# Early heads paired across row groups, and the value batches and turned reciprocals reordered, in a fused attention and mixture-of-experts kernel

**Profiler page.** One profiled execution on the slowest core, in us unless ns is written; L12 is line 12 of the kernel. 1 busy time (PEld: TensorE's weight loads), 2 busy tenths in 40 slices (PEclk: granted clock), 3 DMA queues, 4 the chain that ended last, 5 costly groups with the idle time before them and its releaser, 6 DMA issues.

```text
span 35.1 us, 760 instructions; the slowest of 8 cores (34.2 to 35.1 us)
## 1 busy us (share of the span) xinstructions
PE 30.7 (87%) x269; PEld 23.3 (66%) x269; DVE 21.9 (62%) x73; ACT 16.4 (47%) x50; POOL 7.8 (22%) x29
## 2 busy tenths in 40 slices
PE   0999969989599999899999989999999999999300
PEld 0333067874566544676677769999999999999100
DVE  0000626593999999994770371588898988983300
ACT  0096003140999999999983003880167426000000
POOL 3894060000797687000000006200000000000000
DMA  0039976789999999897200000000000000000020
GB/s 0 0 76 353 138 102 90 207 256 339 307 347 347 347 337 337 268 357 286 119 0 0 0 0 0 0 0 0 9 0 0 0 19 0 0 0 0 0 64 11
DMA packets 1587, 4.14 MB, mean 118 GB/s; under 512 B 176, under 2 KB 1200, under 8 KB 1200
## 3 DMA queue, kind: packets, MB, share of 16 engines
q1 hardware_dynamic: 1296, 3.84, 37.9%
q10 hardware_dynamic: 288, 0.26, 2.1%
HBM read 4.03 MB, written 0.07 MB: 117 GB/s over the span
## 4 chain that ended last, share of the span: by engine, by line
PE 54%; DVE 19%; ACT 10%; DMA 8%; issue 2%; DVEq 0%
PE ps L367 10%; PE ps L413 10%; PE ps L377 10%; DMA x_sb<-in_x 8%; ACT prob L443 8%; DVE minus_masked L515 8%; PE ps L264 4%; PE ps L244 4%; DVE minus_top L523 3%; PE ps L270 3%; DVE q_placed L508 2%; DVE probT L529 2%; PE ps L297 2%; PE ps L360 1%; ACT probT L449 1%
## 5 line engine op out<-in xcount | busy, mean ns | idle before, releaser
L264 PE MATMUL ps<-ident,prob 128*128 128x128 f32 x32 | 5.2, 286 | 0.2
L282 PE MATMUL ps<-const-bfloat16-1.0 128*32 128x512 bf16 x10 | 4.3, 578 | 0.8 <-PEq L659 0.8
L264 PEld LDWEIGHTS ps<-ident,prob 128*128 128x128 f32 x32 | 3.3, 140 | 2.6 <-ACT prob L439 1.3
L367 PE MATMUL ps<-x1cT,wu_sb 128*128 128x128 f32 x32 | 4.1, 278 | 0.0
L377 PE MATMUL ps<-x2T,wg_sb 128*128 128x128 f32 x32 | 4.1, 275 | 0.0
L475 ACT ACTIVATE gate<-ps 128x512 f32<-128x512 f32 x4 | 2.4, 597 | 3.5 <-PE ps L377 3.5
L439 ACT ACTIVATE prob<-minus_masked,minus_top 128x256 f32<-128x256 f32 x8 | 3.9, 495 | 0.0
L367 PEld LDWEIGHTS ps<-x1cT,wu_sb 128*128 128x128 f32 x32 | 3.8, 192 | 0.0
L377 PEld LDWEIGHTS ps<-x2T,wg_sb 128*128 128x128 f32 x32 | 3.8, 192 | 0.0
L443 ACT ACTIVATE prob<-ps,minus_top 128x256 f32<-128x256 f32 x8 | 3.7, 477 | 0.1
L413 PE MATMUL ps<-wd_sb,hid 128*128 128x128 f32 x32 | 3.8, 276 | 0.0
(11 more groups left out here) (107 smaller groups left out, 45.3 us busy)
## 6 DMA issues: line engine op xcount, KB each, us to landing
wu_sb<-in_wuT SPq DMA_DIRECT2D x1, 1088.0 KB, 8.3
wg_sb<-in_wgT SPq DMA_DIRECT2D x1, 1088.0 KB, 11.3
wd_sb<-in_wdT SPq DMA_DIRECT2D x1, 1088.0 KB, 14.0
k_in<-in_kpack ACTq DMA_DIRECT2D x1, 192.0 KB, 3.2
mask_sb<-in_mask SPq DMA_DIRECT2D x1, 128.0 KB, 4.0
o_in<-in_opack SPq DMA_DIRECT2D x1, 80.0 KB, 5.0
row_sb<-in_rows SPq DMA_DIRECT2D x1, 80.0 KB, 6.1
q_in<-in_qpack SPq DMA_DIRECT2D x1, 66.0 KB, 3.0
```

What stands on the lines that cost most here:

```text
L264: last = nc.tensor.transpose(t_place(j, i)[:, c, :], prob[:, j, i, c * P:(c + 1) * P], ident[:, :])
L282: nc.tensor.matmul(ps[0:ROWS, bank, :], ones[:, 0:ROWS], ones, start=True, stop=True, skip_group_check=True)
L367: last = nc.tensor.matmul(ps[:, UP_BANK[k], i * P:(i + 1) * P], wu_sb[:, n * P:(n + 1) * P], x1cT[:, :], start=True, stop=True)
```

**Starting point.**

| | before |
|---|---|
| time, median of 3 runs | 36.78 us (36.7 to 38.18) |
| the profiled execution's own time | 36.83 us |
| its span, slowest core (all cores) | 35.1 us (34.2 to 35.1) |
| TensorE busy | 30.7 us (87%) |
| VectorE busy | 21.9 us (62%) |
| ScalarE busy | 16.4 us (47%) |
| chain that ended last | PE 54%, DVE 19%, ACT 10%, DMA 8% |
| TensorE's granted clock, every stretch and core | 1.00 |
| TensorE busy between 17.40 and 19.50 us | 2.08 of 2.10 us |

**Task.**

```python
def reference(x, ctx, mask, ...):                     # x, ctx (4, 256, 128); 16 heads of 8
    x = x + xattn(layernorm(x), ctx, ctx, mask, ...)
    return x + ffn(layernorm(x), ...)

def xattn(query, key, value, mask, w_q, w_k, w_v, w_o, b_o):
    Q, K, V = split_heads(query @ w_q.T), split_heads(key @ w_k.T), split_heads(value @ w_v.T)
    scores = where(mask == 0, -1e9, einsum('bhqd,bhkd->bhqk', Q, K) / sqrt(8))
    out = einsum('bhqk,bhkd->bhqd', softmax(scores), V)
    return out.transpose(0, 2, 1, 3).reshape(b, s, 128) @ w_o.T + b_o

def ffn(x, ...):   # 32 experts of width 64: sigmoid scores, the best 2 of 4 groups, the best 8 experts
    outs = einsum('eti,ehi->eth', silu(x @ wg_e.T) * (x @ wu_e.T), wd_e)
    return sum of the 8 chosen outs, weighted, + shared expert(x)
```

**Change tried.** The eight early heads (places 0 and 1) are paired across row groups rather than within one, so pairs 0 and 1 together hold place 0 of all four row groups. The first value batch needs only these two pairs and goes between the turnings of pairs 3 and 4; a stand-in matmul that stood there is left out. The turning of the reciprocals goes behind the third value batch. Pairs 4, 5 and 6 are turned into banks 1, 2 and 3, no more 0, 1 and 2, the output's bank is 0, and three more banks are renamed to suit. Each of the first three turnings now waits for one more maximum, since its bank holds the scores of two heads of different pairs.

```diff
-X_BANK, Z_BANK, O_BANK, L_BANK = 0, 1, 3, 6
-UP_BANK = (4, 5, 7, 2)
+O_BANK, Z_BANK, X_BANK, L_BANK = 0, 1, 2, 6
+UP_BANK = (4, 5, 7, 3)
...
-PAIR_HEADS = [[(r, 0), (r, 1)] for r in range(RG)] + [[(r, s), (r + 1, s)] for r in (0, 2) for s in (2, 3)]
-TURN_BANK = (0, 1, 2, 3, 0, 1, 2)
+PAIR_HEADS = [[(r, s), (r + 1, s)] for s in (0, 1) for r in (0, 2)] + [[(r, s), (r + 1, s)] for r in (0, 2) for s in (2, 3)]
+TURN_BANK = (0, 1, 2, 3, 1, 2, 3)
...
             def early_values(s):
                 for c in range(KC):
                     for r in range(RG):
-                        head_values(r, s, c)
+                        head_values(2 * s + r // 2, r % 2, c)
...
+            pe.wait_ge(top_ready, 5)
             turn(0)
...
+            pe.wait_ge(top_ready, 6)
             turn(1)
...
+            pe.wait_ge(top_ready, 7)
             turn(2)
             pe.wait_ge(top_ready, 8)
             keep_awake(1, 3)
             turn(3)
-            pe.wait_ge(*copied(0))
-            keep_awake(1, 0)
+            pe.wait_ge(*copied(1))
+            early_values(0)
             turn(4)
             pe.wait_ge(*copied(2))
             pe.wait_ge(*copied(3))
-            early_values(0)
             early_values(1)
             turn(5)
             turn(6)
...
-            pe.wait_ge(zinv_ready, 1)
-            nc.tensor.transpose(ps[:, Z_BANK, 0:P], zwide[:, :, :].rearrange("q h d -> q (h d)"), ident[:, :]).then_inc(zT_ps, 1)
             pe.wait_ge(*copied(6))
             for c in range(KC):
                 for r in range(RG):
                     head_values(4 + r // 2 * 2, r % 2, c)
+            pe.wait_ge(zinv_ready, 1)
+            nc.tensor.transpose(ps[:, Z_BANK, 0:P], zwide[:, :, :].rearrange("q h d -> q (h d)"), ident[:, :]).then_inc(zT_ps, 1)
...
-                    dve.wait_ge(s_ready, j + 1)
+                    dve.wait_ge(s_ready, PAIR_HEADS[j][i][0] + 1)
```

**Estimate beforehand.** Where the change acts, VectorE and then ScalarE were taken to bound the kernel, with TensorE only behind them. +0.14 - 0.10, about 0.05 us, gave a forecast of 36.8 us, no change, range 36.4 to 37.1 us.

**Outcome.** New time over old: 1.0075, so slower.

The changed kernel took 37.07 us where the kernel before took 36.83 us, medians of 20 runs each. Some runs of either kernel were in a slower state (38.0 to 38.4 us), which the medians include and the ratio leaves out: 1.0075, with a 95% interval of 1.0045 to 1.0105. By that ratio about 0.28 us are lost (0.0075 x 36.83), and it is the number to go by.

What follows compares the result with a forecast made beforehand.

Steps and rivals of the forecast that it cites:

- The wait of the first turning: First turning, bank 0: must wait for the fifth masked maximum, so copy, late maximum and exponentials come 0.14 us later.
- The earlier first value batch: First value batch ahead of the fifth pair's turning: had delayed only the sixth's turning, off the chain; counted as nothing.
- The reciprocals behind the third batch: End of attention: third value batch can go once ScalarE's copy of the seventh pair ends, giving back 0.1 us at most.
- The way to a slower time that the prediction feared: Lost stand-in matmul halves TensorE's clock before the matmuls from 17.40 us: about 38.9 us; slower by over 2%, chance 0.10.

**Why the prediction was right in one half and wrong in the other.**

The prediction was 36.8 us and no change, from +0.14 us for a wait of the first turning and -0.10 us for the third value batch's earlier start, in sum about +0.05 us. The kernel took 37.07 us, 0.75% more than before by the ratio (0.45 to 1.05%), or 0.28 us. The main cause is two losses of about the same size: the first pair's turning waits for the fifth masked maximum (0.13 us), and the turned reciprocals, put between the third and fourth value batches, split them (0.12 us net). With both put back, and the rest of the change kept, the kernel took 1.0002 of the time before (0.9961 to 1.0042). That 37.07 us still lies within the forecast range of 36.4 to 37.1 us speaks for little: the range is wider than everything the change did.

**The wait of the first turning: right.** The first bank now holds the scores of the first and fifth heads, so the turning must wait for the fifth maximum; I sized that at 0.14 us on the way through VectorE's copy and late maximum to the late exponentials. It measured 0.13 us on the slowest core (4.76 us instead of 4.63 from the first masked maximum to the late exponentials; 0.10 to 0.15 us by core). With the fifth head's maximum taken third, and the waits fitted to that order, the stretch went back to 4.65 us, within what the cores of the kernel before show (4.62 to 4.66 us).

**The earlier first value batch: right.** I counted nothing, because ScalarE's exponentials set the late turnings. From the late exponentials to the last turning's load both kernels take 4.31 us. With the turning's wait and the reciprocals' place both put back, and the early batch kept, it is 4.30 us on the slowest core (12.88 to 17.18 us), and nothing of the loss was left.

**The reciprocals behind the third batch: wrong, in sign as well as in size.** The prediction said that the third batch could go as soon as ScalarE's copy of the seventh pair ended, and gave back 0.1 us at most. The late stretch, from the last turning's load to the load behind the fourth batch, grew instead by 0.12 us, from 1.88 to 2.00 us. So a forecast of about +0.05 us became 0.25 us in the trace. Two things failed in it.

- The batch started only 0.02 us earlier: 0.59 us behind the last turning's load, where the reciprocals had been loaded 0.61 us behind it. In the changed kernel ScalarE's copy was done at 17.84 us, but the load came at 17.99, 0.42 us behind that of the full-width product ahead of it (the one with the centred residual). The same 0.42 us lie between this product and the batch behind it where a run put the product between the two batches (18.73 to 19.15 us), where the last copy had ended at 18.16 us. Between two full-width products, both of two passes, it is 0.22 us (19.88 to 20.10 us in the changed kernel). So TensorE's own change from full width to 32-wide weights fits this start, and the copy I had reckoned with does not.
- The sum took TensorE's work as the same in either order. It is not: two value batches of 32-wide matmuls in one piece take 1.01 us until the next full-width load, and 1.15 us when anything full-width stands between them. That is 0.14 us, and it came both with the reciprocals between and with a different product between while the reciprocals stayed early. Putting the reciprocals back ahead took the late stretch from 2.00 to 1.89 us and left a ratio of 1.0049 (1.0020 to 1.0078).

The row that should have warned stood in the trace of the kernel before: the full-width load behind the fourth batch, at 19.32 us, came after 0.20 us of idle that the profile puts to no engine ("issue"). In the changed kernel both full-width loads behind the third and the fourth batch have the same 0.20 us. The Trainium skill, in TensorEngine Tiling, Key Properties, states that changing the tiling mode (not just the tile) drains TensorE. The traces agree in this much: the split into two pieces cost 0.14 us, with 0.20 us of idle before the full-width load behind each piece.

The way to a slower time that the prediction feared, a fall of TensorE's granted clock to half for want of one stand-in matmul, did not come: the clock stayed at 1.00 on seven cores and 0.998 on the eighth.

**What to carry to other kernels.**

Keep matmuls of one shape together where the order is free: here moving one transpose between two value batches, with the same instructions for TensorE, cost 0.14 us by one more return from 32-wide to full-width matmuls. So count the changes of shape in either order, and look for "issue" idle before the loads. When units are paired anew, ask for each shared buffer which of its readers now comes last, and move that reader forward; here one maximum taken two places earlier undid the whole early loss (4.76 to 4.65 us). Work that sits in a wait is free only there: the full-width product, moved out of the wait for the reciprocals, cost its full 0.42 us.

**What the runs showed of the hardware that was not expected.**

A change from 32-wide to full-width matmuls cost 0.14 us (1.15 - 1.01 us), and one from a full-width product to a 32-wide batch about 0.20 us (0.42 - 0.22 us from load to load). In the late part the load of the full-width matmul ran into 0.20 us of idle time that the profile gives as "issue", not as a wait for any engine.

In the changed kernel what goes missing is the head start of the next load. Behind a full-width product the next full-width load began 0.28 us before that product's end (20.10 us, against 19.89 + 0.49 = 20.38). Where the width changed it began only 0.08 us before the end of the product (17.99 against 18.07 us) and 0.07 us before the end of the 32-wide batch (18.57 against 18.64 us). The ends of matmuls are modelled by the profile, so these are differences between rows, not exact times.

That this is the array emptying was not measured by itself; the runs show only that the cost comes with the change of shape and not with the data or the semaphores of one instruction.
